# Decoder layer with recurrence and experts: norm statistics from summing residual adds and a squaring pass on ScalarE

**Trace summary.** How to read it: one execution, slowest core, us unless ns; L and a number is a source line. 1 busy time by engine, 2 the same in 40 slices (tenths; PEclk the granted TensorE clock), 3 DMA queues, 4 the chain that set the end, 5 groups by cost and what they waited for, 6 DMA issues and landing times.

```text
span 258.4 us, 3454 instructions
## 1 busy us (share of the span) xinstructions
PE 219.3 (85%) x1062; PEld 160.3 (62%) x1062; DVE 221.2 (86%) x403; ACT 157.8 (61%) x292; POOL 165.0 (64%) x153
## 2 busy tenths in 40 slices
PE   0897897997896898888788899978897999989992
PEld 0342237754563775665567597867685988878871
DVE  0399989999997999999998999999999588955863
ACT  2545588685775756757754676676768488613530
POOL 3336104997986889894996699684999359323002
PEclk9999778699799999999999999999999999999999
DMA  7990496233484663644416051405172400000001
GB/s 252 384 401 32 84 179 130 84 105 78 142 147 88 94 113 76 139 79 84 110 56 160 4 160 51 116 0 124 41 118 47 124 22 0 20 0 23 22 0 41
DMA packets 21244, 25.37 MB, mean 98 GB/s; under 512 B 1677, under 2 KB 19478, under 8 KB 20968
## 3 DMA queue, kind: packets, MB, share of 16 engines
q1 hardware_dynamic: 20328, 23.98, 37.8%
q10 hardware_dynamic: 898, 1.18, 1.3%
HBM read 23.96 MB, written 1.20 MB: 97 GB/s over the span
## 4 chain that ended last, share of the span: by engine, by line
PE 26%; DVE 19%; issue 5%; ACT 4%; POOL 2%; POOLq 0%; DVEq 0%; ACTq 0%
DVE psS L1052 5%; PE psA L563 3%; PE psA L564 3%; PE psS L388 3%; DVE prods L1061 3%; PE psA L570 3%; PE psS L583 3%; DVE s_wk L1191 2%; PE psA L561 2%; PE psA L428 2%; ACT psS L723 1%; PE psS L611 1%; DVE s_x L1101 1%; DVE s_wk L1189 1%; ACT L867 1%
## 5 line engine op out<-in xcount | busy, mean ns | idle before, releaser
L1336 POOL TENSOR_TENSOR dBu<-Bb,du 128x1024 f32<-128x1024 f32 x32 | 75.6, 2363 | 19.7 <-DVE psS L1052 18.5
L1052 DVE TENSOR_TENSOR_SCAN psS<-psS,dBu 128x512 f32<-128x512 f32 x64 | 78.0, 1220 | 2.2 <-ACT psS L723 1.9
L723 ACT ACTIVATE psS<-delta,aneg 128x256 f32<-128x256 f32 x128 | 55.3, 470 | 20.8 <-DVE prods L1061 19.6
L1061 DVE TENSOR_TENSOR prods<-psS,Cb 128x512 f32<-128x512 f32 x64 | 43.0, 673 | 0.0
L1346 POOL TENSOR_TENSOR psm<-prods 128x512 f32<-128x512 f32 x31 | 40.4, 1302 | 3.9 <-PE psS L388 2.0
L388 PE MATMUL psS<-psm,s_pkC 128*128 128x256 f32 x124 | 33.0, 391 | 2.2 <-POOL psm L1346 2.1
L388 PEld LDWEIGHTS psS<-psm,s_pkC 128*128 128x128 f32 x124 | 23.0, 194 | 7.0 <-POOL psm L1346 2.8
L1313 POOL TENSOR_SCALAR ve<-mv 128x1 f32<-128x1 f32 (+1 forms) x20 | 4.2, 210 | 33.6 <-DVE mv L1083 21.4
L563 PE MATMUL psA<-ew_hi,x2h 128*128 128x512 f32 x60 | 23.8, 397 | 0.0
L564 PE MATMUL psA<-ew_lo,x2h 128*128 128x512 f32 x60 | 23.6, 394 | 0.0
L570 PE MATMUL psA<-ew_hi,x2l 128*128 128x512 f32 x58 | 18.2, 395 | 0.0
(11 more groups left out here) (204 smaller groups left out, 472.8 us busy)
## 6 DMA issues: line engine op xcount, KB each, us to landing
Bb<-bc_rows SPq DMA_DIRECT2D x16, 512.0 KB, 7.0
Cb<-bc_rows SPq DMA_DIRECT2D x16, 512.0 KB, 5.5
prods<-in_ew SPq DMA_DIRECT2D x2, 512.0 KB, 8.1
s_xT<-in_xT SPq DMA_DIRECT2D x1, 1024.0 KB, 10.4
dBu<-in_ew SPq DMA_DIRECT2D x2, 512.0 KB, 11.2
s_x<-in_x SPq DMA_DIRECT2D x1, 1024.0 KB, 13.2
out<-th SPq DMA_DIRECT2D x8, 128.0 KB, 1.7
s_pkC<-in_pkC ACTq DMA_DIRECT2D x1, 577.5 KB, 4.3
```

Source lines behind the costliest of these rows:

```text
L723: ins = act.activation(ring(i)[:, h * S:(h + 1) * S], delta[:, e, b * S:(b + 1) * S], ACT.Exp, scale=aneg[:, n:n + 1])
L1052: dve.tensor_tensor_scan(ring(i), ring(i), dBu[:, s % 2, j * 512:(j + 1) * 512], 0.0, ALU.mult, ALU.add).then_inc(scan_ok, 1)
L1061: dve.tensor_tensor(prods[:, s % 2, j * 512:(j + 1) * 512], ring(i), Cb[:, r % 2, (i % 4) * 512 % TOK:(i % 4) * 512 % TOK + 512], ALU.mult ...
L1336: pool.tensor_tensor(dBu[:, e, :].rearrange("p (j l) -> p j l", j=4), Bb[:, r % 2, :].rearrange("p (j l) -> p j l", j=4), du[:, e, b * S:( ...
```

**Old kernel.**

- time, median of 3 (lowest to highest): 261.31 us (260.62 to 261.64)
- the profiled execution's own time: 260.16 us
- its span: 258.4 us
- TensorE matmul busy: 219.3 us, 85%
- TensorE weight load busy: 160.3 us, 62%
- VectorE busy: 221.2 us, 86%
- ScalarE busy: 157.8 us, 61%
- GpSimd busy: 165.0 us, 64%

**Computes.**

```python
def layernorm(x, eps=1e-5):
    m = mean(x, -1); v = var(x, -1)
    return (x - m) / sqrt(v + eps)
# x: [4, 256, 256] (B, S, H), ctx: [4, 256, 128]
x = layernorm(x + attn(x))                 # 16 heads, keys and values kept by an importance mask
x = layernorm(x + ssm(ctx, z=x))           # state recurrence over 256 positions, 16 states, gated by silu(x)
x = layernorm(x + ffn(x))                  # router, top 2 of 8 experts, gelu, weighted sum, projection
# ssm, per position: state = state * exp(delta * A) + (delta * u) * B;  y = state . C
```

**Modification.** The residual of the first norm and of the second is written by an instruction that also accumulates its row sum (`sum1`, `sum2`); the second's 512-column pass becomes two of 256. ScalarE turns the sum into the negative mean (`neg1`, `neg2`) and makes a pass of squares of the row less its mean, which accumulates the sum of squared deviations (`sq1`, `sq2`); the squares themselves (`dev`) are not used. GpSimd makes the power -0.5 from that sum and the shift from the negative mean. The two statistics instructions of VectorE are left out for all eight first norms and for six of eight second norms; the last pair keeps them. GpSimd's part of the first norms moves by half an iteration.

```diff
--- before.py
+++ after.py
@@ -165,7 +165,11 @@
         x2, fin = x1, x1
         st = sb("st", [P, 6])
         st2 = sb("st2", [P, 2, 6])
-        mv1, mv2, mv3 = (sb(f"mv{i}", [P, NT, 2]) for i in (1, 2, 3))
+        sum1, sum2 = sb("sum1", [P, NT]), sb("sum2", [P, NT])
+        neg1, neg2 = sb("neg1", [P, NT]), sb("neg2", [P, NT])
+        sq1, sq2 = sb("sq1", [P, NT]), sb("sq2", [P, NT])
+        dev = sb("dev", [P, 2, H])
+        mv2, mv3 = (sb(f"mv{i}", [P, NT, 2]) for i in (2, 3))
         ve1, ve2, ve3 = (sb(f"ve{i}", [P, NT]) for i in (1, 2, 3))
         rs1, rs2, rs3 = (sb(f"rs{i}", [P, NT]) for i in (1, 2, 3))
         mhalf = sb("mhalf", [P, NT])
...
@@ -629,7 +633,7 @@
                     pe.wait_ge(lg_ok, 1)
                     y_turns(1)
                 if r in (8, 10):
-                    pe.wait_ge(y2_ok, (r - 6) // 2)
+                    pe.wait_ge(y2_ok, 2 * ((r - 6) // 2))
                     x2_turn((r - 8) // 2)
                 if r == 14:
                     router(2)
@@ -674,7 +678,7 @@
                     expert_pair(r - 10, 1)
                     mixed_proj(r - 11)
                 if r == 13:
-                    pe.wait_ge(y2_ok, 3)
+                    pe.wait_ge(y2_ok, 6)
                     x2_turn(2)
                 if r >= 11:
                     sum_paired(2 * r - 1)
@@ -818,6 +822,22 @@
                 act.wait_ge(ls_ok, b + 1)
                 act.activation(le[:, :, :], ls[:, :, :], ACT.Exp).then_inc(le_ok, 1)
 
+            def squares1(t):
+
+                act.wait_ge(y1_ok, t + 1)
+                act.mul(neg1[:, t:t + 1], sum1[:, t:t + 1], -1.0 / H).then_inc(neg1_ok, 1)
+                act.wait_ge(neg1_ok, t + 1)
+                act.activation(dev[:, 0, :], x1[:, t, :], ACT.Square, bias=neg1[:, t:t + 1], accum_out=sq1[:, t:t + 1]
+                               ).then_inc(sq1_ok, 1)
+
+            def squares2(b):
+                act.wait_ge(y2_ok, 2 * b + 2)
+                act.mul(neg2[:, 2 * b:2 * b + 2], sum2[:, 2 * b:2 * b + 2], -1.0 / H).then_inc(neg2_ok, 1)
+                act.wait_ge(neg2_ok, b + 1)
+                for t in (2 * b, 2 * b + 1):
+                    act.activation(dev[:, t % 2, :], x2[:, t, :], ACT.Square, bias=neg2[:, t:t + 1], accum_out=sq2[:, t:t + 1]
+                                   ).then_inc(sq2_ok, 1)
+
             def norm1(t):
                 act.wait_ge(nm_ok, t + 1)
                 act.activation(x1[:, t, :], x1[:, t, :], ACT.Identity, scale=rs1[:, t:t + 1], bias=nm1[:, t:t + 1]
@@ -875,13 +895,15 @@
                 act.copy(cT[:, :, :].rearrange("p m t -> p (m t)"), mix_bank(t)).then_inc(cT_ok, 1)
 
             for r in range(ITER):
-                first, second, fourth = r - LAG, r - LAG - 1, r - LAG - 3
+                first, second, third, fourth = r - LAG, r - LAG - 1, r - LAG - 2, r - LAG - 3
                 if r >= 1:
                     exp_unit(4 * r + 2)
                 if r == 1:
                     block_keys(0)
                 if r in (8, 10):
                     x2_high((r - 8) // 2)
+                if r == 13:
+                    squares2(2)
                 if r == 14:
                     gate_exp(2)
                 if 0 <= first < NT:
@@ -910,8 +932,12 @@
                 if 0 <= fourth < NT:
                     norm1(fourth)
                     gate_tanh(fourth)
+                if 0 <= third < NT:
+                    squares1(third)
                 if r < 15:
                     exp_unit(4 * r + 4)
+                if r in (7, 9):
+                    squares2((r - 7) // 2)
                 if r == 11:
                     gate_exp(1)
                 if r == 13:
@@ -1085,15 +1111,8 @@
             def residual1(t):
                 dve.wait_ge(wo_mm, t + 1)
                 dve.wait_ge(xb_ok, t + 1)
-                dve.tensor_tensor(x1[:, t, :], psA[:, 2, 0:256], xb[:, t, :], ALU.add).then_inc(y1_ok, 1)
-
-            def stats1(t):
-                dve.wait_ge(y1_ok, t + 1)
-                dve.bn_stats(st[:, :], x1[:, t, :]).then_inc(stats_ok, 1)
-
-            def moments1(t):
-                dve.wait_ge(stats_ok, t + 1)
-                dve.bn_aggr(mv1[:, t, :], st[:, :]).then_inc(mv1_ok, 1)
+                dve.scalar_tensor_tensor(x1[:, t, :], psA[:, 2, 0:256], 1.0, xb[:, t, :], ALU.mult, ALU.add,
+                                         accum_out=sum1[:, t:t + 1]).then_inc(y1_ok, 1)
 
             def gate_z(t):
 
@@ -1114,17 +1133,19 @@
 
             def residual2(b):
 
-                tiles = slice(2 * b, 2 * b + 2)
                 src = turned_bank(b)
                 dve.wait_ge(yT_mm, b + 1)
-                dve.tensor_tensor(x2[:, tiles, :], src.rearrange("p (q h) -> p q h", q=2), x1[:, tiles, :], ALU.add).then_inc(y2_ok, 1)
+                for q in range(2):
+                    t = 2 * b + q
+                    dve.scalar_tensor_tensor(x2[:, t, :], src[:, q * H:(q + 1) * H], 1.0, x1[:, t, :], ALU.mult, ALU.add,
+                                             accum_out=sum2[:, t:t + 1]).then_inc(y2_ok, 1)
 
             def moments2(b):
-                dve.wait_ge(y2_ok, b + 1)
+                dve.wait_ge(y2_ok, 2 * b + 2)
                 for q in range(2):
                     dve.bn_stats(st2[:, q, :], x2[:, 2 * b + q, :]).then_inc(stats2_ok, 1)
                 for q in range(2):
-                    dve.wait_ge(stats2_ok, 2 * b + q + 1)
+                    dve.wait_ge(stats2_ok, q + 1)
                     dve.bn_aggr(mv2[:, 2 * b + q, :], st2[:, q, :]).then_inc(mv2_ok, 1)
 
             def norm2(b):
@@ -1220,7 +1241,6 @@
                     logits(0)
                 if r == 13:
                     residual2(2)
-                    moments2(2)
                 if r == 14:
                     logits(2)
                     gate_ranks(2)
@@ -1232,10 +1252,6 @@
 
                 scan(4 * r + 1)
                 times_c(4 * r)
-                if 0 <= third < NT:
-                    stats1(third)
-                if 0 <= third < NT:
-                    moments1(third)
                 if r in (7, 9):
                     residual2((r - 7) // 2)
                 if r in (8, 10):
@@ -1247,8 +1263,6 @@
                     normalise(second)
                 if 0 <= fourth < NT:
                     gate_z(fourth)
-                if r in (7, 9):
-                    moments2((r - 7) // 2)
                 if r == 6:
                     gated(0)
                 if r in (9, 11):
@@ -1307,11 +1321,22 @@
                 ins.then_inc(pool_step, 1)
                 pool.wait_ge(pool_step, steps[0])
 
-            def rstd(mv, ve, rs, t, done, ready, n=1):
-
-                pool.wait_ge(ready, t + n)
+            def rstd(mv, ve, rs, t, done, ready, n=1, seen=None):
+
+                pool.wait_ge(ready, t + n if seen is None else seen)
                 link(pool.tensor_scalar(ve[:, t:t + n], mv[:, t:t + n, 1], EPS, 1.0, ALU.add, ALU.mult))
                 pool.tensor_tensor(rs[:, t:t + n], ve[:, t:t + n], mhalf[:, t:t + n], ALU.pow).then_inc(done, n)
+
+            def rstd_of(sq, ve, rs, t, done, ready, n=1):
+
+                pool.wait_ge(ready, t + n)
+                link(pool.tensor_scalar(ve[:, t:t + n], sq[:, t:t + n], 1.0 / H, EPS, ALU.mult, ALU.add))
+                pool.tensor_tensor(rs[:, t:t + n], ve[:, t:t + n], mhalf[:, t:t + n], ALU.pow).then_inc(done, n)
+
+            def shifts_of(neg, rs, nm, t, done, ready, n=1):
+
+                pool.wait_ge(ready, t + n)
+                pool.tensor_tensor(nm[:, t:t + n], neg[:, t:t + n], rs[:, t:t + n], ALU.mult).then_inc(done, n)
 
             def shifts(mv, rs, nm, t, done, ready, n=1):
 
@@ -1372,8 +1397,8 @@
             products(1)
             for s in range(STEPS):
                 if s == 26:
-                    rstd(mv2, ve2, rs2, 4, rs2_ok, mv2_ok, 2)
-                    shifts(mv2, rs2, nm2, 4, nm2_ok, rs2_ok, 2)
+                    rstd_of(sq2, ve2, rs2, 4, rs2_ok, sq2_ok, 2)
+                    shifts_of(neg2, rs2, nm2, 4, nm2_ok, rs2_ok, 2)
                 if s >= 1:
                     add_pair(s - 1)
                 if s + 2 < STEPS:
@@ -1384,12 +1409,12 @@
                     pool.tensor_tensor(xb[:, t, :], s_x[:, t, :], s_bo[:, :], ALU.add).then_inc(xb_ok, 1)
                 if s in (14, 18):
                     t = s // 2 - 7
-                    rstd(mv2, ve2, rs2, t, rs2_ok, mv2_ok, 2)
-                    shifts(mv2, rs2, nm2, t, nm2_ok, rs2_ok, 2)
-                if 2 * LAG + 4 <= s < 2 * LAG + 4 + 2 * NT and s % 2 == 0:
+                    rstd_of(sq2, ve2, rs2, t, rs2_ok, sq2_ok, 2)
+                    shifts_of(neg2, rs2, nm2, t, nm2_ok, rs2_ok, 2)
+                if 2 * LAG + 5 <= s < 2 * LAG + 5 + 2 * NT and s % 2 == 1:
                     t = s // 2 - LAG - 2
-                    rstd(mv1, ve1, rs1, t, rs1_ok, mv1_ok)
-                    shifts(mv1, rs1, nm1, t, nm_ok, rs1_ok)
+                    rstd_of(sq1, ve1, rs1, t, rs1_ok, sq1_ok)
```

(11 more changed lines are left out.)

**Effect.** The edit cost 1.2% of the run time.

Over 20 runs each the changed kernel took 263.3 us and the kernel before 261.1 us (medians). The ratio is 1.012, 95% interval 1.009 to 1.015: about 3 us slower, where 259.4 us was forecast. Some executions of either kernel fall into a state that is some per cent slower; the medians are over all executions, every ratio in this text compares the others alone, and so the two do not always divide out.

A forecast was written before the change was run, and what follows sets the result against it. VectorE was taken to bound the kernel from about 100 to 180 us, TensorE with its expert products from about 183 us. 261.3 - 2.8 (gain arriving) + 0.9 (second stage) = 259.4 us, range 256.4 to 262.3.

The forecast's parts named there:

- VectorE loses 7.2 us of statistics and gains 1.4 to 3.6 us for the sums: VectorE, first stage: norm statistics and aggregates removed, 4.8 + 2.4 us; sums added on eight first residuals and two second-residual pairs.
- Net 4.7 us off VectorE, 3.6 to 5.8: VectorE, first stage: removed statistics less added sums leave 3.6 to 5.8 us less work, 4.7 taken.
- About 1 us an iteration on ScalarE, 14 us in all: ScalarE: a small multiply (0.27 us) and a squaring with a read of its sum (0.7 us) added per tile.
- ScalarE idles 31 us for VectorE and TensorE, so it nearly has room, and 60% of the gain arrives: First stage: ScalarE's waits, 19.6 and 11.4 us, nearly hold the added work; 2.8 of 4.7 us arrive, some exponentials late.
- 0.9 us back in the stage of the experts: Second stage: two more squarings ahead of exponentials and gelus, and the last second residual split, cost 0.9 us.
- The strongest way to the other side, near 264 us: From 100 to 200 us ScalarE sets the pace, its exponentials holding the scans: near 264 us; slower was given 0.15.

**Why the prediction was wrong.**

**The main cause** of the slower kernel is where ScalarE's added work stands. The squarings stand ahead of the two copies, of the turned probabilities and of the turned attention output, on which TensorE's next projection waits, with the next scores behind it in TensorE's fixed order and VectorE's next scans behind those. ScalarE's added work alone, at the places of the change and with nothing taken off VectorE, made the kernel 1.4% slower (ratio 1.014, 1.005 to 1.022), and TensorE's projection waited 7.1 us for ScalarE, against 2.9 us before. The same work behind the two copies left the time as it was (1.003, 0.999 to 1.007), with a wait of 2.9 us. The ends of the two intervals meet; the traces part them, with 98.0 us for the eight iterations where VectorE sets the pace (4 to 11) against 94.8, and 94.8 in the kernel before, while ScalarE was busy for 68.2 us in both. In the changed kernel TensorE's wait was 8.3 us, and in these iterations VectorE's idle time grew by 7.6 us while its work shrank by 4.0: 3.6 us longer.

A second cause kept the saving small: GpSimd's part of the first norms moved by half an iteration, and two of VectorE's operations then ran into GpSimd's wide work. With ScalarE's added work left out the kernel was 1.0% faster than before, with GpSimd's steps put back as well 1.6%.

Point by point:

- *VectorE loses 7.2 us of statistics and gains 1.4 to 3.6 us for the sums.* The sums were cheaper than assumed: the residual that sums took 0.414 us, the plain add 0.411, and the read of the sum 0.08, where +0.1 to +0.28 us had been taken.
- *Net 4.7 us off VectorE, 3.6 to 5.8.* Its busy time in the eight iterations fell by 4.0 us (90.5 to 86.5), inside the range, but with some luck: the sums cost less than taken, and a part of the change was left out of the sum, GpSimd's power and shift, which moved by half an iteration. In the kernel before one of the eight gate operations fell beside wide work of GpSimd and took 1.29 us, the others about 0.42; in the changed kernel five did, three of them beside its 1.3 us pair sum, took 0.83 to 1.35 us and ended 0.3 us after GpSimd's operation. All eight took 7.0 us, 4.2 before, and four small weightings of the router 1.9 us for 0.9. With VectorE's part alone (constants in place of ScalarE's results) the kernel was 1.0% faster (0.990, 0.985 to 0.995), with gate operations of 7.8 us; with GpSimd's steps put back to their old place too, 1.6% faster (0.984, 0.978 to 0.990), with 3.4 us. That the old place mends the gate operations is shown by the traces; what it gains in time is not, as the two intervals overlap.
- *About 1 us an iteration on ScalarE, 14 us in all.* High: the three instructions of a first norm took 0.88 us added up and 0.72 in the program, as they overlap, and ScalarE's busy time grew by 8.1 us.
- *ScalarE idles 31 us for VectorE and TensorE, so it nearly has room, and 60% of the gain arrives.* This is the step that failed. Idle time summed over a kernel is room only at the place where it lies. ScalarE's idle time lay ahead of the exponentials and the maxima; at the copies it had next to none: before, the eight copies of the turned probabilities waited 0.4 us in all and those of the turned output 0.3, and in the changed kernel the former never waited for anything. What stood ahead of this copy moved it: in iteration 7, with 1.9 us of squarings ahead of it, it began 9.70 us after the iteration's first scan, and 8.47 us before the change, and in that iteration VectorE itself had become 1.3 us quicker. So nothing of the gain arrived: the eight iterations took 3.6 us more, not 2.8 less. The trace of before showed the signal: the projection already waited 2.9 us for ScalarE.
- *0.9 us back in the stage of the experts.* Not seen: from iteration 12 to the end it took 85.0 us, 85.4 before.
- *The strongest way to the other side, near 264 us: ScalarE sets the pace and its exponentials hold the scans.* The engine and the time were right, 263.3 us measured, the path was in the main another. Of VectorE's 12.4 us of waits from 70 to 190 us in the changed kernel 9.1 were for TensorE's projection, scores and values, 2.3 for exponentials (none before), 2.2 of these at one place in iteration 11. With ScalarE's part alone the exponentials were waited for 0.2 us, and the loss was there.

How much of the 3.6 us TensorE's clock carries is open. In the changed kernel it fell twice in iterations 4 to 11, at 121.3 and at 148.6 us, during and after waits for ScalarE of 1.83 and 1.66 us; the granted clock was 0.72 in 6 us and 0.76 in 7 us, which is at most 1.7 us of full-speed work each time. At the second place VectorE lost only 0.4 us waiting behind TensorE, and the 2.0 us by which iteration 10 grew are the gate and the router's weighting beside GpSimd (1.35 and 1.24 us for 0.41 and 0.17). The clock never fell in these iterations in the kernel before, nor with the squarings behind the copies. But a wait alone does not settle it: at the begin of iteration 4 TensorE waited 1.9 us for the same copy in the kernel before and in the changed one and kept 2.4 GHz, while with VectorE's part alone the same wait went with a fall; and with ScalarE's part alone the clock fell once more at 134 us, with no wait of over 0.2 us in the 2 us before it. The two halves of the change do not add up either: +3.1 us for ScalarE's part and -1.0 for VectorE's (-2.1 without iteration 4, where its trace had the lower clock) make +2.1 at most, and +3.6 was measured. In the changed kernel the squares are also needed by GpSimd, which in the parts they are not; whether that is the reason was not tested. A kernel with all of the change and both placements mended was not tried.

**What to carry to other kernels.**

Before work is moved to an engine that is idle a third of the time, look at what stands behind the new place in that engine's order, and who waits for it: a wait in the view before (here 2.9 us of TensorE for ScalarE's copy) marks a place with no room. And cost every instruction that a change moves, even by half an iteration on an engine off the path: what it then runs beside can take back the gain.

**What the runs showed of the hardware.**

- VectorE's fused operation on 256 columns of f32, both inputs in the on-chip memory, took 0.42 us beside one-column operations of GpSimd, and 1.33 us when it started 0.2 us into GpSimd's 1.26 us pair sum; it ended 0.28 us after that sum. In the changed kernel five of them overlapped a wide operation of GpSimd, and each ended 0.27 to 0.30 us after it. The same form with one input in PSUM, the residual, took 0.414 us in the mean of all eight, and 0.42 us at 123.68 us, wholly inside GpSimd's product of 2.36 us. The Trainium skill, "SBUF — State Buffer", section "SBUF: two separate sides", says that VectorE and GpSimd share a pair of ports as an exclusive lock held for a whole instruction, also against a VectorE operation with two SBUF inputs; these numbers agree.
- A fused add of 256 columns with a sum took 0.414 us and 0.08 for the read of the accumulator on VectorE, the plain add 0.411; on ScalarE the read took 0.187 us, and the negative mean of one column as much again.
- A wait of 1.83 us of TensorE for ScalarE went with a fall of the granted clock to 0.50, and four products of 256 columns took 2.08 us for 1.13. A wait of 1.87 us at the begin of iteration 4 of the same trace left the clock at 1.00. The Trainium skill, "TensorE: Matmul & The Clock Gate", section "Part 1: The HAM clock gate", says that activity releases a throttle and idling brings it back; the first wait agrees, the second shows that the length of one wait does not decide it.
